# Eight landing slots for the feed-forward weights, four of them in borrowed tiles

## The diff under test

The weight tiles go through eight slots: the four of `raw`, and four halves of the two `stage` tiles, which nothing else uses until the first attention weight is split. The slot, the count of loads that a slot has seen and the load before in the same slot are worked out by three helpers. All eight opening weights are issued in one go ahead of the scales, and the x tiles 4 and 5 now wait until the tile that held their place has been turned. The attention weights go through the four slots of `raw` as before, and the first two of them wait for the last weight's low part before they write to `stage`.

```diff
@@ -83,6 +83,7 @@
         dram[k] for k in ("x", "wqkv", "wo", "wg", "wu", "wd", "sg", "su", "sd"))
     xT_out, wqkvT_out, woT_out, gate_out = scratch
     RAW_RING, STAGE_RING, X_RING, H_RING, GU_RING = 4, 2, 2, 2, 3
+    WEIGHT_RING = RAW_RING + 2 * STAGE_RING
 
     ctx = ExitStack()
     with ctx:
@@ -129,7 +130,7 @@
         consts_zero = sem("consts_zero")
         ident_ready = sem("ident_ready")
         scales_in = sem("scales_in")
-        raw_in = [sem(f"raw_in{i}") for i in range(RAW_RING)]
+        raw_in = [sem(f"raw_in{i}") for i in range(WEIGHT_RING)]
         x_in = [sem(f"x_in{i}") for i in range(TPG)]
         stats_done = sem("stats_done")
         moments_done = sem("moments_done")
@@ -171,8 +172,23 @@
                 return wdT[:, c, part].rearrange("p (c n) -> p c n", c=KC)
             return (wgT if kind == "g" else wuT)[:, c, part]
 
+        def raw_slot(r):
+
+            return r % WEIGHT_RING if r < len(WEIGHTS) else (r - len(WEIGHTS)) % RAW_RING
+
+        def raw_uses(r):
+
+            return sum(raw_slot(q) == raw_slot(r) for q in range(r + 1))
+
+        def raw_before(r):
+
+            return max((q for q in range(r) if raw_slot(q) == raw_slot(r)), default=None)
+
         def raw_tile(r):
-            return raw[:, r % RAW_RING, :].rearrange("p (c n) -> p c n", c=KC)
+            slot = raw_slot(r)
+            if slot >= RAW_RING:
+                return stage[:, (slot - RAW_RING) // 2, (slot - RAW_RING) % 2].bitcast(F32)
+            return raw[:, slot, :].rearrange("p (c n) -> p c n", c=KC)
 
         def x_tile(k):
 
@@ -231,20 +247,20 @@
 
         def sp_program(sp, beside_last):
             def load_x(k):
-                if k >= TPG + X_RING:
-                    sp.wait_ge(turned, k - X_RING + 1)
+                if k >= TPG:
+                    sp.wait_ge(turned, k - (X_RING if k >= TPG + X_RING else TPG) + 1)
                 sp.dma_start(x_tile(k), x[k]).then_inc(x_semaphore(k), 16)
 
             def load_raw(r):
-                if r >= RAW_RING:
-                    sp.wait_ge(lo_done, r - RAW_RING + 1)
-                dst = raw[:, r % RAW_RING, :]
+                if raw_before(r) is not None:
+                    sp.wait_ge(lo_done, raw_before(r) + 1)
+                dst = raw_tile(r).rearrange("p c n -> p (c n)")
                 if r < len(WEIGHTS):
                     kind, c = WEIGHTS[r]
-                    sp.dma_start(dst.bitcast(I32), {"g": wg, "u": wu, "d": wd}[kind][c]).then_inc(raw_in[r % RAW_RING], 16)
+                    sp.dma_start(dst.bitcast(I32), {"g": wg, "u": wu, "d": wd}[kind][c]).then_inc(raw_in[raw_slot(r)], 16)
                 else:
                     j = r - len(WEIGHTS)
-                    sp.dma_start(dst, wqkv[j] if j < QKV_TILES else wo[j - QKV_TILES]).then_inc(raw_in[r % RAW_RING], 16)
+                    sp.dma_start(dst, wqkv[j] if j < QKV_TILES else wo[j - QKV_TILES]).then_inc(raw_in[raw_slot(r)], 16)
 
             def store_staged(j):
                 sp.wait_ge(lo_done, len(WEIGHTS) + j + 1)
@@ -262,14 +278,12 @@
 
             for k in range(TPG):
                 load_x(k)
-            for r in weights_in(-1)[:RAW_RING]:
+            for r in weights_in(-1):
                 load_raw(r)
             sp.dma_start(sd_row[:, :], sd.rearrange("(a n) -> a n", a=1).to_broadcast([P, DIM])).then_inc(scales_in, 16)
             with nc.allow_non_contiguous_dma(reason="two columns of scales, once"):
                 sp.dma_start(s_col[:, 0, :], sg.rearrange("(c p) -> p c", p=P)).then_inc(scales_in, 16)
                 sp.dma_start(s_col[:, 1, :], su.rearrange("(c p) -> p c", p=P)).then_inc(scales_in, 16)
-            for r in weights_in(-1)[RAW_RING:]:
-                load_raw(r)
             for r in weights_in(0)[:2]:
                 load_raw(r)
             for k in tiles_turned(2):
@@ -305,7 +319,7 @@
             def high_of_weight(i):
                 if i == 0:
                     act.wait_ge(consts_zero, 5)
-                act.wait_ge(raw_in[i % RAW_RING], 16 * (i // RAW_RING + 1))
+                act.wait_ge(raw_in[raw_slot(i)], 16 * raw_uses(i))
                 act.activation(weight_place(i, 0), raw_tile(i).bitcast(I32), ACT.Identity,
                                bias=minus_zero_point[:, :], scale=1.0).then_inc(hi_done, 1)
 
@@ -319,7 +333,9 @@
 
             def high_of_staged(j):
                 r = len(WEIGHTS) + j
-                act.wait_ge(raw_in[r % RAW_RING], 16 * (r // RAW_RING + 1))
+                act.wait_ge(raw_in[raw_slot(r)], 16 * raw_uses(r))
+                if j < STAGE_RING:
+                    act.wait_ge(lo_done, len(WEIGHTS))
                 if j >= STAGE_RING:
                     act.wait_ge(stage_out[j % STAGE_RING], 16 * (j // STAGE_RING))
                 act.copy(stage[:, j % STAGE_RING, 0], raw_tile(r)).then_inc(hi_done, 1)
```

## The computation

```python
def _qlinear(x, wq, scale):
    W = (wq.astype(jnp.float32) - ZERO_POINT) * scale[:, None]   # ZERO_POINT 128
    return jnp.einsum('bsd,hd->bsh', x, W)

# x (2, 1024, 512); 1408 hidden columns; w_qkv (3072, 512); w_o (512, 2048)
xn = _layernorm(x)
s = attention(xn)                       # 16 heads of 128, 4 for keys and values, RoPE, causal
gate = _silu(_qlinear(xn, wq_gate, s_gate))
up = _qlinear(xn, wq_up, s_up)
g = _silu(_qlinear(gate * up, wq_down, s_down))
return x + s * g
```

## Where the time went without the edit

| | |
|---|---|
| time, median of 3 runs | 1345.33 us (1344.91 to 1350.14) |
| time of the profiled execution | 1348.42 us |
| its span | 1346.6 us |
| granted TensorE clock, mean | 0.992 |
| TensorE matmuls busy | 1304.7 us (97%) |
| VectorE busy | 994.4 us (74%) |
| ScalarE busy | 773.2 us (57%) |
| GpSimd busy | 562.1 us (42%) |
| chain that ended last, TensorE's share | 87% |

### Profiler output for the unedited kernel

One profiled execution on the slowest core, in us unless ns is written; L12 is line 12 of the kernel. 1 busy time (PEld: TensorE's weight loads), 2 busy tenths in 40 slices (PEclk: granted clock), 3 DMA queues, 4 the chain that ended last, 5 costly groups with the idle time before them and its releaser, 6 DMA issues.

```text
span 1346.6 us, 21116 instructions
## 1 busy us (share of the span) xinstructions
PE 1304.7 (97%) x6982; PEld 1106.3 (82%) x6982; DVE 994.4 (74%) x2475; ACT 773.2 (57%) x1668; POOL 562.1 (42%) x601
## 2 busy tenths in 40 slices
PE   6899999998999999999999999999999999999998
PEld 5677888877888888888888888888888888888876
DVE  6844453227987886878788989897887778687996
ACT  5734343226665566566566655665575657565762
POOL 1222222226535463544445535544554545345432
PEclk9899999998999999999999999999999999999999
DMA  6639676230251271136113733452144126203332
GB/s 199 210 139 329 253 285 228 82 98 23 72 142 56 64 200 59 25 87 197 45 33 98 226 95 104 133 148 64 48 135 117 48 64 183 77 9 79 118 94 94
DMA packets 117454, 160.15 MB, mean 119 GB/s; under 512 B 18528, under 2 KB 68192, under 8 KB 116832
## 3 DMA queue, kind: packets, MB, share of 16 engines
q1 hardware_dynamic: 117344, 158.77, 39.2%
HBM read 120.86 MB, written 37.88 MB: 118 GB/s over the span
## 4 chain that ended last, share of the span: by engine, by line
PE 87%; DVE 6%; issue 2%; DMA 2%; ACT 1%; POOL 1%; SPq 0%; ACTq 0%; DVEq 0%; POOLq 0%
PE s_ps L1378 14%; PE a_ps L1402 13%; PE y_ps L1417 13%; PE s_ps L1360 13%; PE gu L542 12%; PE t_ps L1391 9%; PE s_ps L1361 6%; PE y L557 5%; PE s_ps L1368 2%; DVE pT L1304 1%; DVE pbuf L1297 1%; DMA raw<-in_wg 1%; DMA wqkvT_scratch<-stage 1%; DVE yacc L1326 1%; DMA xt<-xT_scratch 0%
## 5 line engine op out<-in xcount | busy, mean ns | idle before, releaser
L1217 ACT CAST pT<-t_ps 128x512 fp32r<-128x512 f32 x288 | 164.8, 587 | 149.2 <-PE t_ps L1391 119.7
L1360 PE MATMUL s_ps<-wT,xt 128*128 128x512 f32 x672 | 238.8, 396 | 0.3 <-DMA xt<-xT_scratch 0.3
L1304 DVE TENSOR_TENSOR pT<-t_ps,pT 128x512 fp32r<-128x512 f32 x288 | 195.2, 685 | 41.7 <-ACT pT L1217 40.1
L1297 DVE CUSTOM_DVE_ANT_0 pbuf<-s_ps,hide 128x128 f32<-128x128 f32 (+7 forms) x256 | 191.4, 750 | 37.6 <-PE s_ps L1378 34.9
L1205 ACT ACTIVATE pbuf<-pbuf,least 128x128 f32<-128x128 f32 (+7 forms) x256 | 199.2, 782 | 6.7 <-DVE least L1297 6.7
L1378 PE MATMUL s_ps<-k_low,q 128*128 128x512 f32 (+3 forms) x768 | 195.2, 369 | 6.9 <-DVE k_low L1284 3.3
L1417 PE MATMUL y_ps<-woT,aT 128*128 128x512 f32 x768 | 187.8, 393 | 1.2 <-DVE yacc L1322 0.9
L1361 PE MATMUL s_ps<-wT,xt 128*128 128x256 f32 x672 | 188.0, 280 | 0.0
L1402 PE MATMUL a_ps<-pT,v_low 128*128 128x512 f32 x624 | 176.6, 403 | 0.5 <-DVE pT L1304 0.5
L1417 PEld LDWEIGHTS y_ps<-woT,aT 128*128 128x128 f32 x768 | 141.6, 188 | 31.2 <-issue 1.9
L1391 PE MATMUL t_ps<-ident,pbuf 128*128 128x128 f32 x1152 | 156.3, 274 | 5.7 <-DVE pT L1304 5.6
(11 more groups left out here) (129 smaller groups left out, 2216.2 us busy)
## 6 DMA issues: line engine op xcount, KB each, us to landing
xt<-xT_scratch SPq DMA_DIRECT2D x56, 512.0 KB, 4.2
wT<-wqkvT_scratch SPq DMA_DIRECT2D x48, 512.0 KB, 7.4
woT<-woT_scratch SPq DMA_DIRECT2D x32, 512.0 KB, 6.1
lb<-l_scratch SPq DMA_DIRECT2D x64, 256.0 KB, 4.5
wqkvT_scratch<-stage SPq DMA_DIRECT2D x24, 512.0 KB, 3.3
xT_scratch<-xT SPq DMA_DIRECT2D x4, 2048.0 KB, 7.1
woT_scratch<-stage SPq DMA_DIRECT2D x16, 512.0 KB, 2.9
raw<-in_wqkv SPq DMA_DIRECT2D x24, 256.0 KB, 4.1
```

What stands on the lines that cost most here:

```text
L1217: act.copy(pT[:, k % PT_RING, 0, :], t_ps[:, k % 2, :]).then_inc(pthi_done, 1)
L1297: dve.tensor_tensor_reduce(weights(it, u, h), s_ps[:, slot, 0:cols(u)], hide[:, NST * P - cols(u):], 1.0, HIDDEN, ALU.add, ALU.min, accum_ ...
L1304: dve.tensor_tensor(pT[:, k % PT_RING, 1, :], t_ps[:, k % 2, :], pT[:, k % PT_RING, 0, :], ALU.subtract).then_inc(ptlo_done, 1)
L1360: pe.matmul(s_ps[:, slot, 0:REP * D], lhs, wT[:, wp, c, 0:REP * D], start=first, stop=final)
```

## On the chip

Run time went down by 0.5%.

| | before | after |
|---|---|---|
| median | 1346.38 us (1344.91 to 1350.14, 6 runs) | 1340.11 us (1339.3 to 1342.72, 6 runs) |
| ratio of after to before | | 0.995, 95% interval 0.9937 to 0.9964 |
| profiled execution | 1348.42 us, span 1346.6 us | 1339.93 us, span 1338.2 us |
| granted TensorE clock, mean | 0.992 | 0.997 |
| TensorE matmuls busy | 1304.7 us (97%) | 1301.4 us (97%) |

The account below looks back on a forecast made before the run. TensorE's matmuls were taken to bound the first 76 us, with one hole. Removing 7.00 us idle and 2.5 us slow matmuls, less 0.6 us, gives about 8.9 us: 1336.4 us, range 1333.8 to 1341.5.

Parts of the forecast that it names:

- The hole is a queue: At chunk 2 TensorE idles 7.00 us for ScalarE's SiLU, held up by weights queued behind the 2 MB store.
- The timing of the store and of weights 13 and 14: In the opening, store issued at 17 us, landed by 26; weights 13 and 14 near 27, SiLU by about 33 us.
- 7.00 us of idle time and 2.5 us of slow matmuls go: At chunk 2, TensorE's 7.00 us wait vanishes and the twelve matmuls behind it fall from 5.49 to 2.96 us.
- 0.6 us for the low part of h, now late: Behind chunk 2's SiLU, the first low part of h comes late, taking an estimated 0.6 us off the gain.
- VectorE "may eat part": Around the hole, VectorE, busy 30.32 of 35 us, must do the same work sooner and may reduce the gain; unsized.
- The rival, that the extra 1 MB in the opening delays the start: Some 4.5 us of extra loads delay TensorE's start and the store still keeps the hole: 1350 us; slower, chance 0.03.
- The shift should arrive whole at the end. So about 8.9: Behind the verdict TensorE is busy 40.00 of 40 us, so the whole gain of about 8.9 us reaches the end.

## Looking back

### Why the prediction had the mechanism right and the size too large

The main cause of the gain is a hole in TensorE's work that is gone: 7.00 us at chunk 2 in the trace before, none after it, and with it the slow matmuls behind the hole, 5.49 us before and 3.06 us after.

- **"The hole is a queue": right.** ScalarE's SiLU stood behind a weight that was issued behind the 2 MB store of the turned x. With eight slots and that store held back to its old time, the hole was 6.00 us again and the kernel took 1345.46 us, as before the change (ratio 0.9989, 0.9974 to 1.0003). With four slots and only the store moved ahead of three weights, the hole was 1.99 us and the kernel took 1341.73 us (ratio 0.9963, 0.995 to 0.9977). So the store's place alone brings the larger part in the traces: from the start of chunk 0's up matmuls to the first ones behind the verdict it took 57.93 us before, 51.98 with the store moved and 49.76 with the whole change. In the times on one chip it is about half, 4.2 of 8.3 us. The further slots bring the rest, as four slots still make ScalarE wait 1.03 and 0.43 us for weights. The Trainium skill (DMA: Bandwidth & Descriptors, "Two DMAs through the same engine are not ordered") says that within one queue of one DMA engine descriptors start in order, though they are pipelined; the trace before agrees: a weight issued 0.47 us behind the store reached ScalarE 9.0 us after its issue.
- **The timing of the store and of weights 13 and 14: right.** The store was put at 17 us and went out at 16.80; weight 13 was put near 27 us and landed near 26; the SiLU was put at 33 us and ran from 32.12 to 32.79.
- **7.00 us of idle time and 2.5 us of slow matmuls go: right.** The up matmuls of chunk 2 start 6.92 us sooner and the next thing behind them 9.30 us sooner. This is what rows show of the clock: in the table by stretch of the kernel before, it was granted 0.50 of full speed, 1.2 GHz, in the matmuls behind the hole; of the changed kernel, 1.00, 2.4 GHz.

```profile
39.75:45.20 5.45, 5.45 (x13) 4.18 (x14) 5.42 (x9) 4.34 (x10) 1.47 (x1) 0.50 0.59 199
```

```profile
32.80:35.80 3.00, 3.00 (x14) 2.37 (x14) 2.96 (x6) 2.23 (x4) 0.32 (x1) 1.00 0.92 307
```

- **0.6 us for the low part of h, now late: nearly right.** TensorE waits 0.65 us for it, and in all the gain falls by 0.82 us, from 9.30 to 8.48, at the matmuls behind it.
- **VectorE "may eat part", put at nothing in the sum: this step failed, by about half a microsecond.** TensorE branches on a copy of the verdict that VectorE writes. Counted from the start of chunk 5's up matmuls, that copy started 3.66 us later before the change and 4.53 us later after it, and the first matmul behind the branch came 8.40 and 8.15 us later in two traces before, 8.78, 8.92 and 8.83 us in three after. With the verdict's two instructions moved ahead of VectorE's statistics, TensorE's wait for them shrank from 1.04 to 0.18 us, but the copy came no sooner (4.52 us) and the branch ended no sooner; that the copy's lateness is the cause is not shown by a run that moves it.
- **The rival, that the extra 1 MB in the opening delays the start: did not come.** TensorE's first gate matmul started at 14.02 us, and before the change at 14.07 us:

```profile
14.07 4.77 PE L542 MATMUL gu<-xT,wgT 128*128 128x512 f32 x12 [0.77 <-ACT xT L333]
```

- **"The shift should arrive whole at the end. So about 8.9": it arrived in the first pair of traces, but the size was too large.** Of the 9.30 us, 8.48 were left behind the late low part of h and 8.06 behind the verdict (8.17 us if the first group is left out); from there the shift held, with 8.24 us at attention's first matmul and 8.4 us at the end. The timed runs show less: the medians of three comparisons differ by 6.3, 8.3 and 5.2 us. Summing terms of one trace took no account of what varies by itself between executions of one kernel. The largest such term that the traces show is in the opening: the first twelve matmuls took 4.77 and 3.04 us in two traces of the kernel before, and 4.93, 3.04 and 5.34 us in three of the changed one. Another is the first down product of the second token group, which waits for VectorE to scale the first group's y: 0.41 and 0.16 us before, 0.24, 1.25 and 0.23 us in three traces after. In the mean of these traces (two and three) the spans differ by 1345.1 - 1337.7 = 7.4 us, and the timed runs, 51 and 18, by 6.6 us (5.5 to 7.7).

What stays open: some 1.5 us between the 8.1 us that the traces show up to the verdict and the 6.6 us of the timed runs, whose interval ends at 7.7. The slow start was met in two of three traces after and in one of two before, which would account for about 0.5 us; that the change makes it more frequent can't be told from so few.

### What to carry to other kernels

When a large store and small loads share one queue, look at what stands behind the store in program order and who waits for it: here one line, moved, brought 4.2 us with no further buffer, where the whole change brought 8.3 us on the same chip. Eight slots with the store left late brought nothing that the times can tell; with the store out of the way they brought the rest. And a hole in TensorE's work can be dearer than its length: 7.00 us cost another 2.4 in the matmuls behind it. When a wait goes away, look at what the engine behind it now sets: here VectorE, with the same work in less time, came late at the next point where TensorE needed it.

### What the runs showed of the hardware that was not expected

The same first twelve matmuls took from 3.03 to 5.34 us in eight traces, after the same 0.77 or 0.78 us of idle time, while the rows of the granted clock read 1.00 in that stretch. The Trainium skill (TensorE: Matmul & The Clock Gate, "Part 1: The HAM clock gate") says that the point at which the clock rises after a start varies from run to run; the durations would fit that, but the clock's rows don't show it, and the cause stays open.

How long TensorE stood still did not by itself decide whether the clock fell. Behind 1.99 us of idle time, with four slots and the store early, the clock was granted at 0.62 in the mean and twelve matmuls took 4.61 us. Behind 2.44 us, at the verdict of the kernel before, eight took 2.10 us at a clock of 1.00, as they did behind 1.51 us after the change; behind 2.75 us, with the verdict moved ahead, the next eight took 3.29 us, at a mean of 0.59. The two rows by stretch, of the kernel with four slots and the store early, and of the one with the verdict moved:

```profile
34.80:39.30 4.50, 4.49 (x13) 3.49 (x14) 4.47 (x7) 3.76 (x8) 1.47 (x1) 0.62 0.69 224
```

```profile
68.60:72.00 3.40, 3.34 (x9) 2.71 (x10) 0.00 (x0) 0.02 (x1) 0.00 (x0) 0.59 0.08 28
```
